# One GNN layer on 100,000 nodes: the edges' residual add on GpSimd, the update gate in SBUF, and a new order of the engines' work

## The edit

- The sum of the edges' GRU result (DG) and the gathered rows (XG), written to RES, moves from VectorE (`edge_residual`) to GpSimd (`finish`), at the start of the next step, ahead of the gathers into the slot that it reads. VectorE counts `mix_done` in its place, and before it writes DG again waits for `res_done`.
- The sigmoid of the update gate is written to SBUF (SZ, two buffers) and no longer in place in PSUM; TensorE may write that bank again once the sigmoid is done. Both sigmoids of a chunk now stand together, and the gates are made in the order 0, 1, 2, 3.
- The coefficients of a block are read where they lie, and not copied to a buffer of two first.
- The loops of VectorE, ScalarE and TensorE are written out for all blocks, so that indices and wait values are constants.
- Waits that are met later are listed last, and the two scans get separate counters.
- The order of work in a step is another on VectorE, ScalarE and TensorE.

The diff, with one line of context:

```diff
 AR = 5
-PER_STEP = 15
+PER_STEP = 13
 assert LAST_TILES == TH
...
         SR = [sb(f"SR{i}", [P, 512]) for i in range(2)]
+        SZ = [sb(f"SZ{i}", [P, 512]) for i in range(2)]
         T = sb("T", [P, 512])
...
         HO = [sb(f"HO{i}", [P, TILES, 2 * C]) for i in range(2)]
-        COEF = [sb(f"COEF{i}", [P, TILES, 2]) for i in range(2)]
         VTS = sb("VTS", [P, EB])
...
             shift_ready xn_scaled norm_done h_kept parked_rows
-            vt_done vt_copied qk_done qk_evac scan_done means_ready squares_ready v_ready std_ready
-            o_done od_done t3_done t3_copied g_done sig_g gru_u tanh_g res_done
+            vt_done vt_copied qk_done qk_evac sums_scanned scan_done means_ready squares_ready v_ready std_ready
+            o_done od_done t3_done t3_copied g_done sig_g gru_u tanh_g mix_done res_done
             gathered0 gathered1 gathered2 gathered3 scattered0 scattered1
...
+            def finish(b, tiles=TILES):
+
+                t = slice(0, tiles)
+                pool.wait_ge(q["mix_done"], b.times(1, 1))
+                if b.off > 1:
+                    pool.wait_ge(scattered[b.par], b.next(-2).pair(16 * TILES))
+                    pool.wait_ge(q["parked_rows"], b.times(16, -16))
+                pool.tensor_tensor(RES[b.par][:, t, :], DG[:, t, :], XG[b.slot][:, t, 0, :], ALU.add)\
+                    .then_inc(q["res_done"], 1)
+
             def rows_to_out(index, at, results, done, tiles=TILES):
...
                 ends, more = i.off >= 2, i.off + 2 < BLOCKS
+                if ends:
+                    finish(i.next(-2))
                 if more:
...
             before_last, last = At(None, BLOCKS - 2), At(None, BLOCKS - 1)
+            finish(before_last)
             scatter(before_last, final=True)
+            finish(last, LAST_TILES)
             scatter(last, final=True, tiles=LAST_TILES)
...
-            def coefficients(b):
-                at = b.times(TILES)
-                at = at if isinstance(at, int) else dve.snap(at)
-                making("coef", ts(COEF[b.par][:, :, :], COEFS[:, bass.ds(at, TILES), :], 1.0, None, ALU.mult))
-
             def weights(b):
-                after("coef", "rstd")
+                after("rstd")
                 rs = RSTD[:, E0:E1].rearrange("p (t w) -> p t w", w=2)
-                making("rw", tt(RW[:, :, :], rs, spread(COEF[b.par][:, :, 1], 2), ALU.mult))
+                making("rw", tt(RW[:, :, :], rs, spread(COEFS[:, TILES * b.off:TILES * b.off + TILES, 1], 2), ALU.mult))
...
                 dve.wait_ge(q["sig_r"], i.times(CHUNKS, c + 1))
-                dve.wait_ge(q["gates_done"], i.times(4 * CHUNKS, 4 * c + 2))
+                dve.wait_ge(q["gates_done"], i.times(4 * CHUNKS, 4 * c + 3))
                 making("t", stt(T[:, :], GATE[:, 2, :], DB[:, 2:3], SR[c % 2][:, :], ALU.add, ALU.mult))
...
-                after("t")
-                dve.wait_ge(q["gates_done"], i.times(4 * CHUNKS, 4 * c + 3))
+                dve.wait_ge(q["gates_done"], i.times(4 * CHUNKS, 4 * c + 4))
                 wait(dve, q["tanh_d"], i.times(CHUNKS, c - 1))
+                after("t")
                 tt(U[c % 2][:, :], T[:, :], GATE[:, 3, :], ALU.add).then_inc(q["t_u"], 1)
...
                 wait(dve, q["to_done"], i.times(CHUNKS, c - 1))
-                tt(ZH[c % 2][:, :], HT[c % 2][:, :], GATE[:, 1, :], ALU.mult)
+                tt(ZH[c % 2][:, :], HT[c % 2][:, :], SZ[c % 2][:, :], ALU.mult)
...
                 dve.wait_ge(q["tanh_d"], i.times(CHUNKS, c + 1))
-                stt(ZN[c % 2][:, :], GATE[:, 1, :], 1.0, NN[c % 2][:, :], ALU.subtract, ALU.mult, reverse0=True)\
+                stt(ZN[c % 2][:, :], SZ[c % 2][:, :], 1.0, NN[c % 2][:, :], ALU.subtract, ALU.mult, reverse0=True)\
                     .then_inc(q["y_ready"], 1)
...
                 dve.wait_ge(q["seg_loaded"], i.times(16, 16))
-                wait(dve, q["scan_done"], i.times(2, h))
+                wait(dve, q["sums_scanned"], i.times(2, h))
                 wait(dve, q["o_done"], i.next(-1).times(1))
...
                 m0 = -BIG if first else MX[i.par if h else 1 - i.par][:, before:before + 1]
-                dve.tensor_tensor_scan(S[:, cols], KEEP_B[:, cols], H[:, cols], s0, ALU.mult, ALU.add)
+                dve.tensor_tensor_scan(S[:, cols], KEEP_B[:, cols], H[:, cols], s0, ALU.mult, ALU.add)\
+                    .then_inc(q["sums_scanned"], 1)
+                wait(dve, q["scan_done"], i.times(2, h))
                 dve.tensor_tensor_scan(MX[i.par][:, cols], CAP_B[:, cols], EP[:, cols], m0, ALU.min, ALU.max)\
...
                 dve.wait_ge(q["o_done"], b.times(1, 1))
-                making("t1", tt(T1[:, 0:tiles, :], EPT[:, 0:tiles, C:P], spread(COEF[b.par][:, 0:tiles, 0], C), ALU.mult))
+                making("t1", tt(T1[:, 0:tiles, :], EPT[:, 0:tiles, C:P], spread(COEFS[:, TILES * b.off:TILES * b.off + tiles, 0], C), ALU.mult))
...
                 t = slice(0, tiles)
+                wait(dve, q["res_done"], b.times(1))
                 after("dg")
-                making("dg", tt(DG[:, t, :], DG[:, t, :], NG[:, t, :], ALU.add))
-
-            def edge_residual(b, tiles=TILES):
-                t = slice(0, tiles)
-                if b.j is not None or b.off > 1:
-                    dve.wait_ge(scattered[b.par], b.next(-2).pair(16 * TILES))
-                    dve.wait_ge(q["parked_rows"], b.times(16, -16))
-                after("dg")
-                tt(RES[b.par][:, t, :], DG[:, t, :], XG[b.slot][:, t, 0, :], ALU.add).then_inc(q["res_done"], 1)
+                tt(DG[:, t, :], DG[:, t, :], NG[:, t, :], ALU.add).then_inc(q["mix_done"], 1)
...
                 done[0] = 0
-                reset_n(i, 0)
-                input_n(i, 0)
                 if old:
                     add_x(p, 3)
-                keep_old(i, 0)
-                take_new(i, 0)
+                if new:
+                    edge_stats(n)
+                reset_n(i, 0)
+                input_n(i, 0)
                 scan(i, 0)
                 scan(i, 1)
+                keep_old(i, 0)
                 keep_h(i)
-                reset_n(i, 1)
-                if new:
-                    edge_stats(n)
-                input_n(i, 1)
+                take_new(i, 0)
                 if new:
+                    centre_edges(n)
                     row_stats(n, 0)
+                reset_n(i, 1)
+                input_n(i, 1)
                 keep_old(i, 1)
-                take_new(i, 1)
                 if old:
                     post_scaled(p)
-                if new:
-                    row_stats(n, 1)
+                means(i)
                 if old:
                     post_sum(p)
-                means(i)
+                take_new(i, 1)
+                variances(i)
+                if new:
+                    row_stats(n, 1)
+                variances_up(i)
                 if new:
                     row_stats(n, 2)
+                    row_stats(n, 3)
                 reset_n(i, 2)
-                variances(i)
+                if new:
+                    rstd(n)
                 input_n(i, 2)
-                variances_up(i)
+                add_x(i, 0)
                 if old:
...
                 keep_old(i, 2)
-                if old:
-                    edge_input_n(p, 0)
-                if new:
-                    coefficients(n)
-                    row_stats(n, 3)
-                add_x(i, 0)
-                if new:
-                    centre_edges(n)
-                    rstd(n)
-                    shifts(n)
-                take_new(i, 2)
                 if new:
                     weights(n)
+                    shifts(n)
                 if old:
-                    edge_reset_n(p, 1)
-                    edge_input_n(p, 1)
-                add_x(i, 1)
-                if new:
-                    weighted(n)
+                    edge_input_n(p, 0)
                 reset_n(i, 3)
                 input_n(i, 3)
+                if new:
+                    weighted(n)
+                take_new(i, 2)
+                add_x(i, 1)
                 keep_old(i, 3)
                 if old:
-                    edge_mix_less(p)
-                    edge_mix_times(p)
+                    edge_reset_n(p, 1)
+                    edge_input_n(p, 1)
                 take_new(i, 3)
                 if old:
-                    edge_mix_plus(p)
+                    edge_mix_less(p)
                 add_x(i, 2)
                 if old:
-                    edge_residual(p)
+                    edge_mix_times(p)
+                    edge_mix_plus(p)
...
             dve.sem_inc(q["tables_ready"], 1)
-            coefficients(b0)
             weights(b0)
...
             base[1] += done[0] - after_one
-            for k in range(2, 4):
-                base[0] = At(None, k)
-                step(base[0])
-            with dve.Fori(0, (BLOCKS - 9) // SLOTS) as j:
-                for k in range(SLOTS):
-                    base[0] = At(j, 4 + k, SLOTS)
```

(188 more changed lines are left out.)

## The program it belongs to

```python
h = relu(layernorm(x))                       # x: 100000 x 64, no affine part
m = h @ weight
ew = edge_attr[:, 3:4]
ea = (edge_attr[:, :3] @ W_e + b_e) * ew
msg = concat([m[dst] * ew, m[src] * ew, ea]) @ W_pre + b_pre     # 25000 edges, dst is sorted
mean, mn, mx, std = segment mean, min, max, std of msg by dst    # 0 (std: sqrt(1e-5)) for nodes without edges
amp = log(deg + 1) / avg_log;  att = avg_log / log(deg + 1)
agg = concat([mean, mn, mx, std])
o = concat([m, agg, agg * amp, agg * amp * att]) @ W_post + b_post
gi, gh = o @ W_ih.T + b_ih, h @ W_hh.T + b_hh                    # a GRU cell
r, z = sigmoid(i_r + h_r), sigmoid(i_z + h_z)
n = tanh(i_n + r * h_n)
out = x + (1 - z) * n + z * h
```

## The kernel as it stood

| | |
|---|---|
| time, median of 3 runs | 983.67 us (981.91 to 984.31) |
| the profiled execution | 981.95 us, span 980.3 us |
| instructions | 14520 |
| VectorE (DVE) busy | 867.2 us, 88% |
| TensorE (PE) busy | 818.5 us, 84% |
| ScalarE (ACT) busy | 774.5 us, 79% |
| GpSimd (POOL) busy | 630.9 us, 64% |
| DMA | 121.33 MB, mean 124 GB/s |
| largest group of VectorE | bn_stats of the rows, 392 x 284 ns |
| largest groups of GpSimd | 392 gathers x 1030 ns, 196 scatters x 1138 ns |

### Profiler output for the unedited kernel

How to read it: one execution, slowest core, us unless ns; L and a number is a source line. 1 busy time by engine, 2 the same in 40 slices (tenths; PEclk the granted TensorE clock), 3 DMA queues, 4 the chain that set the end, 5 groups by cost and what they waited for, 6 DMA issues and landing times. The chain is left out here.

```text
span 980.3 us, 14520 instructions
## 1 busy us (share of the span) xinstructions
PE 818.5 (84%) x3801; PEld 503.0 (51%) x3801; DVE 867.2 (88%) x1771; ACT 774.5 (79%) x1602; POOL 630.9 (64%) x604
## 2 busy tenths in 40 slices
PE   1177889999999988999988999988999999999961
PEld 0033555555655645555645555645555655655550
DVE  4869799999999989999989999989999999999861
ACT  1178689889889879889879889879889889889940
POOL 5777046767767775767765767765767777771234
PEclk9999899999999999999999999999999999999996
DMA  4343332533434433433433433433433444352221
GB/s 133 76 140 130 116 115 75 182 123 111 155 121 128 140 122 105 162 121 128 143 123 105 162 121 128 143 123 106 162 122 128 143 137 149 110 180 89 72 86 36
DMA packets 45884, 121.33 MB, mean 124 GB/s; under 512 B 14738, under 2 KB 17752, under 8 KB 39694
## 3 DMA queue, kind: packets, MB, share of 16 engines
q1 hardware_dynamic: 27022, 102.82, 30.1%
q0 software_dynamic: 18816, 18.07, 7.7%
HBM read 82.23 MB, written 39.85 MB: 125 GB/s over the span
## 5 line engine op out<-in xcount | busy, mean ns | idle before, releaser
L440 POOL DMA_INDIRECT XG<-in_x,GIDX x392 | 403.6, 1030 | 218.7 <-issue 111.7
L1171 PE MATMUL GATE<-HT,DW 128*128 128x512 f32 x784 | 373.8, 613 | 40.6 <-ACT HT L953 35.2
L445 POOL DMA_INDIRECT out<-RES,FIRST_SIDX x196 | 223.1, 1138 | 112.5 <-issue 59.2
L953 ACT ACTIVATE XN<-X,SHIFT,RSTD 128x64 f32<-128x64 f32 x784 | 269.9, 432 | 0.6
L1171 PEld LDWEIGHTS GATE<-HT,DW 128*128 128x128 f32 x784 | 137.9, 193 | 202.2 <-issue 99.5
L953 ACT ACTIVATE NN<-U,DB 128x512 f32<-128x512 f32 x98 | 70.8, 722 | 91.2 <-DVE U L601 90.7
L1232 PE MATMUL EP<-SW,HOT 128*128 128x256 f32 x392 | 101.1, 380 | 0.0
L546 DVE BATCH_NORM_STATS2 STATS<-X 128x6 f32<-128x128 f32 x392 | 85.8, 284 | 10.3 <-DMA X<-in_x 10.3
L592 DVE SCALAR_TENSOR_TENSOR T<-GATE,DB,SR 128x512 f32<-128x512 f32 x98 | 73.0, 745 | 21.2 <-ACT SR L953 14.6
L1232 PEld LDWEIGHTS EP<-SW,HOT 128*128 128x128 f32 x392 | 75.3, 192 | 13.8 <-issue 0.2
L1213 PE MATMUL EP<-ROWP,MST 128*128 128x128 f32 x392 | 77.3, 279 | 5.2 <-DVE MX L645 3.8
(11 more groups left out here) (170 smaller groups left out, 1340.7 us busy)
## 6 DMA issues: line engine op xcount, KB each, us to landing
SEG<-seg_rows SPq DMA_DIRECT2D x25, 1536.0 KB, 6.7
X<-in_x SPq DMA_DIRECT2D x24, 1024.0 KB
out<-OUT SPq DMA_DIRECT2D x24, 1024.0 KB, 5.2
parked<-RES SPq DMA_DIRECT2D x25, 256.0 KB
XG<-in_x,GIDX POOLq DMA_INDIRECT x392
out<-RES,FIRST_SIDX POOLq DMA_INDIRECT x196, 2.2
ATT<-attr_rows SPq DMA_DIRECT2D x75, 30.0 KB
attr_rows<-X SPq DMA_DIRECT2D x1, 750.0 KB
```

The source lines that it names most:

```text
L440: pool.indirect_dma_start(XG[b.slot][:, t, w, :], None, x, bass.IndirectOffsetOnAxis(GIDX[:, at:at + 1], 0)).then_inc(gathered[b.slot], 16)
L445: pool.indirect_dma_start(out, bass.IndirectOffsetOnAxis(index[:, at + t:at + t + 1], 0), results[:, t, :], None, bounds_check=bound, oob_ ...
L953: return act.activation(out_, in_, func, **kw)
L1171: mm(GATE[:, g, :], DW[:, g, :], HT[c % 2][:, :], start=True, stop=True).then_inc(q["gates_done"], 1)
```

## Measured

The kernel needs nearly the same time, 0.49% less.

The changed kernel takes 979.11 us (976.64 to 980.44, 6 runs) beside 983.70 us for the kernel before: ratio 0.9951, interval 0.9935 to 0.9966. It is faster by half a per cent, where 956 us had been forecast.

A forecast was written before the change was run, and what follows sets the result against it. VectorE was taken to bound the steady part; 983.7 less 17 (operations), 6 (loops) and 10 (waits) gave about 951 us, with 5 us kept back for later scatters and the last block's add: 956 us, range 940 to 976.

The forecast's parts named there:

- VectorE is the limit, and what leaves its queue counts in full: VectorE's steady steps: losing the residual add and coefficient copy saves 0.7 us a step, about 17 us over 24 steps.
- The written-out loops bring 6 us: Loop returns on VectorE: writing the loops out removes three waits on issue, 6.1 us in all.
- Reordering removes about 10 us of waits: VectorE's other waits, 31 us: new order and gate in SBUF save about 10 net, as some new waits arise.
- GpSimd has room for the add: GpSimd's step: works 32.6 us, so an add of 1 to 2 us fits into 3.8 us of slack.
- The gate in SBUF counts nothing: VectorE's mixing operations keep their size with the update gate in SBUF; no time counted.
- The way to the other side: GpSimd's add takes 3 us or more, gathers land late, VectorE waits 2 us a step: about 1000 us; slower 0.12.

## Looking back

### Why the prediction was wrong

The main cause of the measured outcome: the parts of the change that help are worth 26 us, and its new order of work gives 22 of them back, about 16 of these because VectorE holds GpSimd's DMA instructions and the gathered rows then come late. The runs show it as a ladder: before 983.5 us; with only the loops of the three engines written out 961.9; with the residual add on GpSimd and no coefficient copy as well 956.6; with the gate in SBUF too 957.1; with the new order on top (and the waits and counters that go with it, which were not tried apart), which is the whole change, 979.1; and with that order but two groups of row statistics put between VectorE's four operations on pairs of SBUF tensors, 962.9. The kernel before took 982.5 to 983.7 us beside these runs, so a difference is good to about 1 us.

- **VectorE is the limit, and what leaves its queue counts in full** (17 us). Half right. It is the fullest engine, at 186.75 us of 200 before. But with the loops written out first, dropping the add (0.69 us) and the copy (0.17 us) shortened the step only from 35.2 to 35.0 us, and the time from 961.9 to 956.6 us, 5.3 us (4.3 us if each is set against the kernel before beside it). VectorE's pauses grew from 1.1 to 1.5 us in a step, above all with a new wait of 0.4 us for the message copy. The term was sized three to four times too large. The step itself was taken as about 37 us; it was 36.3 us on average, the three long ones included, but no term of the sum rests on this.
- **The written-out loops bring 6 us.** The direction was right, the size was not: alone they bring 21.6 us. The forecast took the wait that is booked as issue (6.1 us in three places) for the whole price. The three steps with a return were 39.5 to 39.8 us long; the 1.9 us at the return were followed by 1.5 us of waiting for a TensorE that had been idle and ran at a granted clock of 0.66. And the ordinary steps went from 35.7 us on average to 35.2 us as well, which is half of the gain. The Trainium skill, in "Runtime: NRT & Kernel Launch", section "Instruction fetch mechanics", says that a taken branch whose target lies outside the fetched window stalls the engine until it is fetched, one reason why kernels are unrolled. The 1.9 us on issue at a return, gone with the loop, fit that; no trace here shows the fetch itself.
- **Reordering removes about 10 us of waits.** Wrong in sign: this is the step that failed. It did remove the waits of 12.5 us for the squared means and 7.6 us for the product. But it put the read of the gathered rows at the start of the step and four operations that read pairs of SBUF tensors back to back. With it the kernel is 22 us slower than without it (979.1 to 957.1), 15 of them in two steps of 42.6 and 42.7 us beside 35.2, where VectorE stood still for 8.3 us each for the gathered rows.
- **GpSimd has room for the add.** The add took 1.27 us, within the assumed 1 to 2 us, and with the old order no step waited for gathered rows. But of the 3.8 us of slack that the forecast counted only 1.26 us were left in the changed kernel, as the step had also become shorter (35.2 us), and one held instruction uses 2.8 us. The Trainium skill, in "GPSIMD Engine Reference", section "Performance versus the Vector engine", puts such an add at about twice VectorE's time; 1.27 beside 0.69 us agrees.
- **The gate in SBUF counts nothing.** Right by itself: 957.1 beside 956.6 us with it added to the old order. But GpSimd's 1.2 us of slack ahead of its add went with it, as its gathers became longer (1080 ns on average, from 977). In the new order it makes two of the four operations readers of two SBUF tensors, and so a part of the run that holds GpSimd.
- **The way to the other side was seen, with the wrong trigger and shape.** The forecast named gathers that land late because the add would take 3 us, 2 us in each step. What happened were two waits of 8.3 us in 22 steps. A gather under the run of four took 3.70 us in place of 0.94; the last gathers of the block were then issued together with the 2 MB of store and load. When the store was made to wait for the gathers, the longest wait fell to 3.0 us, but there was one in 20 steps, each behind a gather held for 3.7 us, and the kernel took 1004.9 us. When VectorE read the rows behind the scans, it waited for none of them, though every step held a gather for 2.8 us; it now reached the scans too early and waited 1.5 us in every step for ScalarE's copy of the messages, and with steps of 36.2 us the kernel took 983.5 us. Of the edits to the changed kernel only breaking up the run helped: no DMA instruction of GpSimd over 1.87 us in the steady part, steps of 34.9 us, 962.9 us.

The Trainium skill, in "SBUF — State Buffer", section "SBUF: two separate sides", says that VectorE and GpSimd share a pair of ports, which one instruction holds to its end, and that an operation with two SBUF inputs takes it against a GpSimd instruction that reads SBUF. The trace agrees as far as it goes: held instructions end 0.82 us after the run, and with the run broken up those of 2.7 us and more are gone. The hold is longer than one VectorE instruction, though: it lasts over up to four of them. And the port itself is not seen in any trace; what the runs show is the dependence on the run of operations.

Still open: of the 6.3 us between the run with the order broken up (962.9) and the old order (956.6), 4.4 lie ahead of the first mix of the edges (135.8 beside 131.4 us in the traces), where the early read waits 12.6 us for the gathers of the second block; the rest was not followed. What puts a step into one position of the two engines or the other was not tested; the step ahead of the second long wait has a pause of 0.46 us on VectorE before its last mix (457.68 us) that ordinary steps lack. Nor was it separated which engine's loop cost the 0.5 us in ordinary steps.

### What to carry to other kernels

Before changing an order of work, list for each engine how much slack it has in a step, and look at the neighbours of the instructions that share something with it: here four VectorE operations on pairs of SBUF tensors in a row, together with an early read of the gathered rows, cost about 16 us that two other operations between them gave back. Measure the parts of a bundled change one by one; half a per cent hid 26 us of gain and 22 of loss. The wait that is booked as issue is the smallest part of a loop's price: 6 us here, where the three steps with a return were 11 to 12 us longer than the others and writing the loops out brought 21.6 us.

### What the runs showed of the hardware

- A DMA instruction of GpSimd takes 0.94 us alone, and 2.8 to 3.8 us where it meets a run of VectorE operations that read two SBUF tensors each, until 0.8 to 0.9 us after the run. Whether it is held goes with where it starts. In the steady steps of the changed kernel 32 started within 0.04 us of the start of one of these operations (as at 431.64 and 432.89 us) and took 0.94 us. Those that started 0.1 to 0.6 us into one were held: 4 for 3.7 to 3.8 us, and 16 that met only the last operation for 1.4 us (as at 434.14 us). In the kernel whose store waits for the gathers, all 21 of 3.7 us had started 0.11 to 0.12 us into the first. The scans ahead of the run, which also read SBUF tensors, held one for 1.9 us only, though another scan followed. This is read from start times; no run was made to test it.
- The position of two engines to each other repeats from step to step: the same four operations and gathers gave steps of 35.17 us where a gather started 0.04 us ahead of the run, and of 37.1 to 37.9 us, in the kernel whose store waits for the gathers, where it started 0.12 us into it.
- After 8.35 us without VectorE, TensorE too was idle from 500 to 505 us, and its granted clock was 0.52 over the next 5 us. VectorE didn't lose more by it: that step was 42.70 us, 7.5 above the others. After the 3 us of idle time behind a loop's return it did lose 1.5 us.

```profile
500.00:505.00 5.00, 0.00 (x0) 0.00 (x0) 2.55 (x10) 1.75 (x6) 3.78 (x5) 0.80 0.57 194
505.00:510.00 5.00, 4.50 (x8) 2.07 (x8) 5.00 (x5) 3.37 (x9) 3.98 (x4) 0.52 0.12 20
```
